# Attention: probability-times-value matmuls five key chunks behind the scores, and the next head's norm moved into a block

## The edit

`probs` grows from four buffers to six. On TensorE the value matmuls of chunk c-5 now follow the scores of chunk c, and those of the last five chunks follow the loop. The exponential of chunk c waits for the value matmuls of chunk c-6 where it waited for those of c-4. `head_norm` for the next head is issued in the second block of a head, behind the scores of chunk 12 and the value matmuls of chunk 7, where it was issued ahead of the third block.

```diff
-    probs = k.sb(esB, "probs", [128, 4 * QBL], BF16)
+    probs = k.sb(esB, "probs", [128, 6 * QBL], BF16)
...
-            if hd + 1 < NH:
-                if qb == 0:
-                    load_head(hd + 1)
-                    head_sq(hd + 1)
-                    if QB == 1:
-                        head_norm(hd + 1)
-                elif qb == min(2, QB - 1):
+            if hd + 1 < NH and qb == 0:
+                load_head(hd + 1)
+                head_sq(hd + 1)
+                if QB == 1:
                     head_norm(hd + 1)
...
             def emit_av(c):
-                pb = c % 4
+                pb = c % 6
...
             for c in range(KC):
-                pb = c % 4
+                pb = c % 6
...
-                if c >= 1:
-                    emit_av(c - 1)
+                if c >= 5:
+                    emit_av(c - 5)
+                if qb == 1 and c == 12 and hd + 1 < NH and QB > 1:
+                    head_norm(hd + 1)
                 k.wait("scalar", dve, negc_hd_mk)
                 k.wait("scalar", pe, sc_mk)
-                if c >= 4:
-                    k.wait("scalar", pe, av_mark[c - 4])
+                if c >= 6:
+                    k.wait("scalar", pe, av_mark[c - 6])
...
-            emit_av(KC - 1)
+            for cc in range(max(0, KC - 5), KC):
+                emit_av(cc)
```

## The program it belongs to

```python
q = jnp.concatenate([q_c, q_r], axis=-1)      # 16 heads, 96 wide
k = jnp.concatenate([k_c, jnp.broadcast_to(k_r, (b, H, L, ROPE_HEAD_DIM))], axis=-1)
scale = 1.0 / (H ** 0.5 + ROPE_HEAD_DIM ** 0.5)
scores = jnp.einsum('bhqd,bhkd->bhqk', q, k) * scale
attn = jax.nn.softmax(scores, axis=-1)
out = jnp.einsum('bhqk,bhkd->bhqd', attn, v)  # v is 64 wide
```

## The kernel as it stood

| | before |
|---|---|
| measured time, median of 2 runs (us) | 11813.2 (11775.55 to 11850.85) |
| the profiled execution's own time (us) | 11408.69 |
| its span on the slowest core, core 2 (us) | 11406.8 |
| spans of all cores (us) | 11267.7 to 11406.8 |
| mean granted clock, median of cores 0 to 3 / 4 to 7 | 0.801 / 0.816 |
| scores, first to last start (us) | 1452.5 to 4928.9 |
| busy over the span: TensorE / ScalarE / VectorE | 70% / 31% / 29% |
| between 1600 and 4700 us: TensorE / ScalarE / VectorE busy (us of 3100) | 2166.86 / 1981.88 / 705.42 |
| granted clock between 1600 and 4700 us | 0.84 |

### Its profile

The page is one execution under the profiler, slowest core; times in us unless marked ns, Lnnn a source line. Parts: engine busy times, 40 slices in busy tenths (PEclk is TensorE's granted clock), DMA queues, the critical chain, the costliest instruction groups (busy, mean ns, idle before and its releaser), DMA issues.

```text
span 11406.8 us, 93800 instructions; the slowest of 8 cores (11267.7 to 11406.8 us)
## 1 busy us (share of the span) xinstructions
PE 7955.3 (70%) x33278; PEld 3196.3 (28%) x33278; DVE 3280.3 (29%) x3760; ACT 3589.7 (31%) x4205; POOL 227.2 (2%) x47
## 2 busy tenths in 40 slices
PE   3555566677677677644433118999999997889987
PEld 1111122222222222212222113444444443333432
DVE  3323322222222222247778430000000006620023
ACT  1222166666666666632233110000000002310011
POOL 0000010000000000000000000000000000000000
PEclk9777788888888888876655559999999997778877
DMA  2111110000000000022267443333333335445489
GB/s 88 61 61 56 50 32 6 6 12 6 6 7 11 6 6 12 0 85 115 113 223 263 127 135 124 107 105 107 115 110 106 107 96 157 155 164 166 145 259 312
DMA packets 400421, 1089.87 MB, mean 96 GB/s; under 512 B 28258, under 2 KB 257634, under 8 KB 337507
## 3 DMA queue, kind: packets, MB, share of 16 engines
q1 hardware_dynamic: 399972, 1083.88, 29.2%
HBM read 771.19 MB, written 312.61 MB: 95 GB/s over the span
## 4 chain that ended last, share of the span: by engine, by line
PE 49%; DVE 19%; ACT 14%; DMA 11%; issue 5%; DVEq 0%; SPq 0%; ACTq 0%; POOL 0%; POOLq 0%
PE ps_g L1260 11%; PE ps_u L1270 10%; ACT probs L776 9%; PE ps_dB L1543 7%; PE ps_av L736 6%; PE ps_s L759 5%; DVE rvb_sb L786 4%; PE ps_d L1403 4%; DMA w2raw<-w_down 2%; PE ps_c L411 2%; DVE tmp L667 2%; DMA x2e_sb<-x_hbm 2%; DVE qmD L1068 1%; DVE statC L879 1%; DMA out<-o_sb 1%
## 5 line engine op out<-in xcount | busy, mean ns | idle before, releaser
L776 ACT ACTIVATE probs<-ps_s,negc_bc 128x1024 bf16<-128x1024 f32 x2048 | 2197.9, 1111 | 845.1 <-PE ps_s L759 825.9
L736 PE MATMUL ps_av<-probs,v_sb 128*65 128x512 bf16 x4096 | 1296.7, 399 | 472.2 <-ACT probs L776 346.2
L1260 PE MATMUL ps_g<-w1g,xq_sb 128*128 128x512 bf16 x5632 | 1295.6, 384 | 123.8 <-DMA xq_sb<-xq_hbm 123.8
L759 PE MATMUL ps_s<-qh_sb,kh_sb 96*128 96x512 bf16 x4096 | 1327.4, 407 | 0.2 <-issue 0.2
L1270 PE MATMUL ps_u<-w1u,xq_sb 128*128 128x512 bf16 x5632 | 1273.0, 379 | 0.0
L1543 PE MATMUL ps_dB<-w2b,hqT_sb 128*128 128x512 bf16 x4224 | 1136.8, 443 | 113.3 <-DMA hqT_sb<-hqT_hbm 93.5
L786 DVE RECIPROCAL rvb_sb<-ps_av 1x1024 bf16<-1x1024 f32 x64 | 419.3, 6552 | 2527.5 <-PE ps_av L736 2448.1
L1286 ACT ACTIVATE sg_sb<-ps_g 128x512 f32<-128x512 f32 x352 | 210.1, 597 | 2319.8 <-PE ps_g L1260 2286.8
L1293 DVE TENSOR_TENSOR hst<-sg_sb,ps_u 128x512 bf16<-128x512 f32 x352 | 242.1, 688 | 2346.0 <-PE ps_u L1270 2346.0
L1260 PEld LDWEIGHTS ps_g<-w1g,xq_sb 128*128 128x128 bf16 x5632 | 555.6, 99 | 808.0 <-issue 159.2
L1270 PEld LDWEIGHTS ps_u<-w1u,xq_sb 128*128 128x128 bf16 x5632 | 551.1, 98 | 664.5
(11 more groups left out here) (140 smaller groups left out, 5664.9 us busy)
## 6 DMA issues: line engine op xcount, KB each, us to landing
xq_sb<-xq_hbm SPq DMA_DIRECT2D x352, 512.0 KB, 3.7
hqT_sb<-hqT_hbm SPq DMA_DIRECT2D x96, 1408.0 KB, 6.6
w1raw<-w_gate_up SPq DMA_DIRECT2D x22, 4096.0 KB, 20.3
w1qT_hbm<-stg SPq DMA_DIRECT2D x22, 2048.0 KB, 8.5
w2raw<-w_down SPq DMA_DIRECT2D x8, 5632.0 KB, 30.4
h_hbm<-hst SPq DMA_DIRECT2D x352, 128.0 KB, 3.2
h_sb<-h_hbm SPq DMA_DIRECT2D x32, 1408.0 KB, 7.0
hqT_hbm<-hqstg SPq DMA_DIRECT2D x32, 1408.0 KB, 7.4
```

The source lines that it names most:

```text
L736: h.matmul(ps_av[:, 512 * j:512 * (j + 1)], v_sb[:, (NH * 65) * c + 65 * hd: (NH * 65) * c + 65 * hd + 65], probs[:, pb * QBL + 512 * j: p ...
L759: h.matmul(ps_s[sb2][:, 512 * j:512 * (j + 1)], kh_sb[:, buf * L + 128 * c: buf * L + 128 * (c + 1)], qh_sb[:, buf * L + q0 + 512 * j: buf ...
L776: "scalar", lambda h, pb=pb, hd=hd, sb2=sb2: h.activation(probs[:, pb * QBL:(pb + 1) * QBL], ps_s[sb2][:, :], AF.Exp, bias=negc_bc[:, hd:h ...
L1260: h.matmul(ps_g[pg][:, :], xq_sb[:, tb * D + 128 * dc: tb * D + 128 * (dc + 1)], w1g[:, buf * DC * 512 + dc * 512: buf * DC * 512 + (dc + ...
```

## Forecast, written ahead of the run

ScalarE and TensorE were taken to share the attention stage's bound, with ScalarE binding after the change. Gains of 183 and 145 us less 30 us gave 298 us, hence 11510 us, 8 times in 10 between 11200 and 11680 us.

## On the chip

Change in run time: -3.1%.

The changed kernel took 11500.57 us (median of 11 runs, 10914.89 to 11648.76) against 11769.12 us (median of 10, 11281.33 to 11906.17) before. In many runs of either kernel the cores of one die or of both were granted a lower clock and took some per cent longer; times called undisturbed leave such runs out, and traces are read on cores that kept the higher clock. The ratio of undisturbed runs is 0.9689, with a 95% interval of 0.9649 to 0.9728: 3.1% faster. Their medians are 11295.19 us before and 10940.68 us after, a difference of 354.5 us.

What follows compares the result with a forecast made beforehand.

Steps and rivals of the forecast that it cites:

- The mechanism: Attention stage: value matmuls stop waiting for the newest exponential, and scores of chunks 2 to 4 hide the epilogue; 298 us net.
- The gain inside a block: Attention blocks: exponentials every 1.06 us instead of 1.19, counted as 0.11 us for 26 chunks of 64 blocks, 183 us.
- ScalarE should bind at about 1.06 us: Inside a block, scores no longer stand behind a fresh exponential's wait, so ScalarE sets 1.06 us a chunk instead of 1.19.
- The term of 183 us: Gain forecast from faster exponentials inside attention blocks: 0.11 us for 26 chunks of 64 blocks.
- about 1.0 us of TensorE: TensorE's need per attention chunk at its fast pace: 2.38 us less waits of 0.35, halved.
- The gain at the boundary: Between blocks: epilogue hidden behind scores of chunks 2 to 4, net 2.3 us at 63 boundaries, 145 us gained.
- The drain: At a block's end: more value matmuls left behind the last exponential, costing 0.7 us per block.
- The norm's move gains nothing: Next head's norm, moved mid-block: waits remain and TensorE restarts slowly, 2 us for each of 15 heads, 30 us lost.
- The strongest counter-case: Attention stage: denser matmuls lower TensorE's granted clock, a chunk needs 1.17 us, the steady gain vanishes, time about 11700 us.

## Review

### Why the prediction was right, and which terms were off

The main cause of the measured gain is that the value matmuls no longer wait for the newest exponential. With only that wait put back into the changed kernel, exponentials inside a block again started 1.19 us apart instead of 1.01 to 1.02 us, a block without a norm took 48.7 us instead of 44.0 us (49.9 us before the change), and the attention stage, from the first to the last reciprocal, 3406.9 us instead of 3101.2 us. Before the change the stage took 3437.3 us; the 336 us between are most of the 354.5 us by which the undisturbed runs differ.

**The time and the direction.** Forecast were 11510 us and a gain of 298 us (2.5%); measured were 11500.57 us and a ratio of 0.9689 (0.9649 to 0.9728), 3.1%. The mechanism was right; that the forecast lies within 10 us of the measured time is luck. It was counted down from 11813.2 us, the median of two runs, where ten runs of the kernel before had a median of 11769.12 us, and two errors of size partly cancelled.

**The gain inside a block was sized too small.** The prediction took half of a pair's 2.12 us, 1.06 us, as the least that an exponential takes, and counted 0.11 us of gain for each of 26 chunks, 183 us in all (its own paces, 1.19 and 1.06 us, differ by 0.13 us). Its step "ScalarE should bind at about 1.06 us" names the right engine with the wrong size: one exponential lasts 1.11 us, but two of them last 2.12 us, so the second starts 1.01 us behind the first, and each further one adds 1.01 us and not 1.06. In the changed kernel 25 exponentials took 25.50 us and started 1.016 us apart. The Trainium skill (ScalarE: Activation LUTs, What ACT_TABLE_LOAD costs) states that back-to-back activations overlap by about 93 ns; the trace agrees, with 1.11 - 1.01 = 0.10 us. The term of 183 us measured 306 us of the stage when the wait was put back. The prediction also took a chunk to need about 1.0 us of TensorE; back-to-back value matmuls of the changed kernel start 0.215 us apart, so that the four of a chunk need 0.86 us, and ScalarE sets the pace.

**The gain at the boundary was sized too large.** The prediction counted 3.0 us per block for the epilogue (it multiplies the result of the block before by the reciprocal of its sums), which now runs beside the scores of chunks 2 to 4, less 0.7 us of drain. With the wait for the epilogue put back alone, the stage grew by 53.5 us, 1.1 us a block without a norm, though the third exponential was 2.0 us later; put back beside the wait for the newest exponential it cost 2.1 us a block. TensorE restarts at half its clock (granted 0.50 over the 9 us measured) after waiting for the reciprocal, and with value matmuls beside the scores it needs 1.71 us a chunk at that pace; chunks that start earlier pay this more often (7.3 chunks a block had their scores issued in that stretch, 6.5 with the epilogue's wait put back). The 3.0 us were read at the third to fifth chunk; they should have been followed to the chunk where the steady pace begins. The drain was sized well: 1.50 us from the last exponential to the reciprocal, against 0.92 us before, 0.6 us.

**The norm's move gains nothing.** That step was right, and its size nearly: 30 us forecast, 40.9 us measured when only the norm was put back ahead of the third block (stage of 3060.3 us, undisturbed runs of 10863.4 and 10915.7 us). The norm makes ScalarE wait about as much longer in either place, 17.85 us at a block's end and 17.77 us in the middle; but in the middle TensorE restarts slowly once more, as the prediction said. The loss is 2.7 us for each of 15 heads, where 2 us were charged; that the restart is all of it was not tested.

**The clock took little of the gain.** The strongest counter-case was that denser matmuls lower the granted clock until a chunk is bound at 1.17 us. In the trace of the changed kernel the score matmuls have a median of 377 ns (379 before), and the granted clock inside a block is 1.00 as before. The mean over a block without a norm falls from 0.88 to 0.85 because the stretch at 0.50 is a larger part of a shorter block, and because it is longer: about 13.6 us against 12.3 us, worked out from these means before rounding. What that 1.3 us costs was not measured.

**The depth of the lag is not the cause.** Value matmuls two chunks behind the scores in place of five gave the same stage, 3100.7 against 3101.2 us. And with both waits put back, but the lag of five and the six buffers kept, a block took 50.8 us, 0.9 us more than before the change: the deep lag costs drain at the end of a block and pays only through the waits that it takes away.

### What to carry to other kernels

When one engine's order alternates a producer and a consumer of the other engine's results, put the consumer just far enough behind that it waits for nothing newer than the producer already waits for; here that is two chunks (tried with six buffers of `probs`, not with four), and more depth only moves time from the beginning of a block to its drain. Take the pace of a pipelined engine from the starts of a long back-to-back run, not from the duration of one instruction or half of a pair. A serial stall that can't be hidden belongs where another stall already stands.

### What was not expected of the hardware

A delay behind a boundary is partly free: while TensorE runs at 0.50 of its clock, a chunk with value matmuls takes 1.71 us instead of 1.0, and of the 2.0 us by which the wait for the epilogue delayed the third exponential 1.1 us were left at the end of the block. Back-to-back exponentials of 128x1024 from PSUM started 1.01 us apart though each lasts 1.11 us and more (median 1140 ns after the change, 1113 ns before): the mean duration of one grew while the pace improved.
